# A head-mixing stage rewritten as one block, with its experts summed from PSUM by VectorE

### Which function is being tuned?

```python
def _L0_ffn_ref(x, gamma1, Wq, bq, Wdown, bdown, Wup, bup, Wo, bo, gamma2, Wg, bg, We):
    D, H, HD, L, E = 128, 16, 8, 64, 8
    b, t = (x.shape[0], x.shape[1])
    h = _rmsnorm(x, gamma1)
    q = (h @ Wq + bq).reshape(b, t, H, HD)
    kv = ((h @ Wdown + bdown) @ Wup + bup).reshape(b, t, H, 2 * HD)
    k, v = jnp.split(kv, 2, axis=-1)
    att = jnp.einsum('bthd,btgd->bthg', q, k) / np.sqrt(HD).astype(np.float32)
    att = jax.nn.softmax(att, axis=-1)
    out = jnp.einsum('bthg,btgd->bthd', att, v).reshape(b, t, D)
    x = x + (out @ Wo + bo)
    h2 = _rmsnorm(x, gamma2)
    gate = jax.nn.softmax(h2 @ Wg + bg, axis=-1)
    combined = jnp.einsum('btd,edf,bte->btf', h2, We, gate)
    return x + combined
...
    x = x + _L0_xattn_ref(_layernorm(x, axis=-1), ctx_512, ctx_512, ...)
    x = x + _L0_ffn_ref(_layernorm(x, axis=-1), L0_ffn_gamma1, ...)
    x = x + _L1_xattn_ref(_layernorm(x, axis=-1), ctx_512, ctx_512, ...)
...
```

### What does the change do?

The three blocks become one. The moments are computed in it, next to the first weight products. Each tile has buffers and semaphores of its own; all engines take the products of both tiles first, then both softmaxes, and so on. The attention scores, a copy of half of the queries, a second copy of some exponentials and the unnormalised output lie in PSUM, where VectorE reads and writes them. GpSimd multiplies 8 heads of queries instead of 9 and 11 or 12 heads of values instead of 10. The gate's maximum goes into the exponential as its bias, and ScalarE sums the exponentials. The experts' products are taken after the gate's product in four halves, and VectorE multiplies each expert's output by its gate, straight from PSUM, and adds it to a running sum (16 operations); ScalarE's scaling into SBUF and the reduction are gone.

The removed lines of the two large blocks are those of the kernel above; the declarations of the tiles and semaphores are left out.

```diff
@@ moments @@
-def moments(nc, g, name, ahead, rms=False):
+def moments(nc, g, name, ahead):
...
@@ head_mix_ffn @@
+    MULTIPLIED, POOLED = 8, (11, 12)
...
-            moments(nc, g, name + "m", ahead, rms=True)
...
-            MULTIPLIED, POOLED = 9, 10
...
-        with ExitStack() as c1:
...
+        ps_t, ps_q, ps_u, ps_y = ([pb(f"ps_{n}{k}", [P, 512]) for k in range(2)] for n in "tquy")
+        att = lambda t: ps_u[t][:, D:3 * D]
+        o_raw = lambda t: ps_u[t][:, D:2 * D]
+        q_here = lambda t: ps_y[t][:, D:D + (H - MULTIPLIED) * DH]
+        e_here = lambda t: ps_y[t][:, 2 * D:2 * D + (H - POOLED[t]) * H]
+        logits = lambda t: ps_y[t][:, 3 * D:3 * D + E]
+        experts = (ps_t, ps_q)
...
+        def products(t, h0, h1):
+            k = qkv[:, t, D:C3].rearrange("p (h d) -> p h d", d=2 * DH)[:, None, :, 0:DH].broadcast_to([P, h1 - h0, H, DH])
+            return prod[:, t, :].rearrange("p (h k d) -> p h k d", h=H, k=H)[:, h0:h1, :, :], k
+        def weighted(t, h0, h1):
+            v = qkv[:, t, D:C3].rearrange("p (k d) -> p d k", d=2 * DH)[:, None, DH:2 * DH, :].broadcast_to([P, h1 - h0, DH, H])
+            return prod2[:, t, :].rearrange("p (h d k) -> p h d k", h=H, d=DH)[:, h0:h1, :, :], v
...
+        block = c.enter_context(nc.Block())
+        @block.sync
+        def _(sp):
+            ahead.load(sp)
+        @block.tensor
+        def _(pe):
+            pe.wait_ge(w.arrived, w.all)
+            nc.tensor.matmul(ps_q[0][:, 0:2 * D], wdT[:, :], wup[:, :], start=True, stop=True).then_inc(folded, 1)
+            nc.tensor.matmul(ps_q[1][:, 0:C3], g.ones[0:1, :], brow[:, :], start=True, stop=False)
+            pe.wait_ge(ready, 1)
+            nc.tensor.matmul(ps_q[1][:, D:C3], bdb[:, :], wup[:, :], start=False, stop=True).then_inc(folded, 1)
+            for t in range(NT):
+                pe.wait_ge(z_done, t + 1)
+                nc.tensor.transpose(ps_t[t][:, 0:P], z[:, t, :], g.ident[:, :]).then_inc(z_turned, 1)
+            for t in range(NT):
+                pe.wait_ge(zT_done, t + 1)
+                pe.wait_ge(keys_copied, 1)
+                if t == 1:
+                    pe.wait_ge(bias_copied, 1)
+                nc.tensor.matmul(ps_q[t][:, 0:C3], zT[:, t, :], wqkv[:, :], start=True, stop=True).then_inc(qkv_mm, 1)
+            wq, wk, wv, wo_n = ahead.tiles("wq", "wk", "wv", "wo")
+            pe.wait_ge(ahead.arrived, ahead.all)
+            for h in range(H):
+                r = nc.tensor.matmul(ps_t[h // 8][:, h % 8 * DC:(h % 8 + 1) * DC], wq[:, h, :], wk[:, h, :], start=True, stop=True)
+            r.then_inc(next_fold, 1)
+            pe.wait_ge(qkv_done, NT)
+            pe.wait_ge(q_copied, NT)
+            for h in range(H):
+                r0, c0 = DC * (h % 2), h // 2 % 4 * D
+                r = nc.tensor.matmul(ps_q[h // 8][r0:r0 + DC, c0:c0 + D], wv[:, h, :], wo_n[:, h, :], start=True, stop=True)
+            r.then_inc(next_fold, 1)
+            def outputs(t):
+                pe.wait_ge(o_done, t + 1)
+                nc.tensor.transpose(ps_u[t][:, 0:P], o[:, t, :], g.ident[:, :]).then_inc(o_turned, 1)
+                nc.tensor.matmul(ps_y[t][:, 0:D], g.ones[0:1, :], bo[:, :], start=True, stop=False)
+                pe.wait_ge(oT_done, t + 1)
+                nc.tensor.matmul(ps_y[t][:, 0:D], oT[:, t, :], wo[:, :], start=False, stop=True).then_inc(o_mm, 1)
+                pe.wait_ge(z2_done, t + 1)
+                nc.tensor.transpose(ps_u[t][:, 0:P], z2[:, t, :], g.ident[:, :]).then_inc(z2_turned, 1)
+                pe.wait_ge(z2T_done, t + 1)
+                nc.tensor.matmul(logits(t), z2T[:, t, :], wg[:, :], start=True, stop=True).then_inc(logit_mm, 1)
+            def half(t, k):
+                nc.tensor.matmul(experts[t][k][:, :], z2T[:, t, :], we[:, k * 512:(k + 1) * 512], start=True, stop=True).then_inc(expert_mm, 1)
+            outputs(0)
+            pe.wait_ge(next_folded, 1)
+            half(0, 0)
+            outputs(1)
+            pe.wait_ge(next_folded, 2)
+            half(1, 0)
+            half(0, 1)
+            half(1, 1)
+        @block.scalar
+        def _(act):
+            act.wait_ge(moments_done, NT)
+            nc.scalar.activation(g.std[:, :], g.mv[:, :, 1], ACT.Sqrt, bias=g.cols[:, 0:1]).then_inc(std_done, 1)
+            act.wait_ge(squares, 2)
+            nc.scalar.activation(g.rms[:, :], sq[:, :, 1], ACT.Sqrt, bias=g.cols[:, 6:7]).then_inc(rms_done, 1)
+            act.wait_ge(w.arrived, w.all)
+            for t in range(NT):
+                act.wait_ge(z_turned, t + 1)
+                nc.scalar.activation(zT[:, t, :], ps_t[t][:, 0:P], ACT.Copy, scale=gamma[:, 0:1]).then_inc(zT_done, 1)
+            def exponents(t):
+                act.wait_ge(centred, t + 1)
+                nc.scalar.activation(eatt[:, t, :], att(t), ACT.Exp, scale=DH ** -0.5).then_inc(exp_done, 1)
+                nc.scalar.activation(e_here(t), att(t)[:, POOLED[t] * H:], ACT.Exp, scale=DH ** -0.5).then_inc(exp_done, 1)
+            exponents(0)
+            act.wait_ge(next_fold, 1)
+            for k in range(2):
+                r = nc.scalar.activation(g.wqk[:, k * 8:(k + 1) * 8, :, :],
+                                         ps_t[k][:, :].rearrange("p (h c) -> p h c", c=DC)[:, :, None, :].broadcast_to([P, 8, 2, DC]),
+                                         ACT.Copy, scale=next_scale)
+            r.then_inc(next_folded, 1)
+            exponents(1)
+            act.wait_ge(next_fold, 2)
+            for k in range(2):
+                for j in range(2):
+                    part = slice(j * DC, (j + 1) * DC)
+                    r = nc.scalar.activation(g.wvo[part, 4 * k:4 * k + 4, j, :], ps_q[k][part, :].rearrange("p (s d) -> p s d", d=D), ACT.Copy)
+            r.then_inc(next_folded, 1)
+            root_ready(nc, g)
+            for t in range(NT):
+                act.wait_ge(o_turned, t + 1)
+                nc.scalar.activation(oT[:, t, :], ps_u[t][:, 0:P], ACT.Copy).then_inc(oT_done, 1)
+                act.wait_ge(z2_done, t + 1)
+                if t == 1:
+                    act.wait_ge(sq_done, 1)
+                nc.scalar.activation(sqr[:, :], z2[:, t, :], ACT.Square, accum_out=ms2[:, t:t + 1]).then_inc(sq_done, 1)
+                act.wait_ge(sq_done, t + 1)
+                nc.scalar.activation(rms2[:, t:t + 1], ms2[:, t:t + 1], ACT.Sqrt, bias=g.cols[:, 6:7], scale=1.0 / D).then_inc(rms2_done, 1)
+                if t == 0:
+                    act.wait_ge(z2_turned, 1)
+                    nc.scalar.activation(z2T[:, 0, :], ps_u[0][:, 0:P], ACT.Copy, scale=gamma2[:, 0:1]).then_inc(z2T_done, 1)
+            for t in range(NT):
+                act.wait_ge(ntop_done, t + 1)
+                nc.scalar.activation(eg[:, t, :], lraw[:, t, :], ACT.Exp, bias=ntop[:, t:t + 1], accum_out=gsum[:, t:t + 1]).then_inc(eg_done, 1)
+            root_ready(nc, g)
+        @block.gpsimd
+        def _(pool):
+            for t in range(NT):
+                pool.wait_ge(qkv_done, t + 1)
+                q = qkv[:, t, 0:D].rearrange("p (h d) -> p h d", d=DH)[:, 0:MULTIPLIED, None, :].broadcast_to([P, MULTIPLIED, H, DH])
+                out, k = products(t, 0, MULTIPLIED)
+                nc.gpsimd.tensor_tensor(out, q, k, ALU.mult).then_inc(prod_pool, 1)
+            for t in range(NT):
+                pool.wait_ge(exp_done, 2 * t + 1)
+                n = POOLED[t]
+                e = eatt[:, t, :].rearrange("p (h k) -> p h k", h=H)[:, 0:n, None, :].broadcast_to([P, n, DH, H])
+                out, v = weighted(t, 0, n)
+                nc.gpsimd.tensor_tensor(out, e, v, ALU.mult).then_inc(weighed, 1)
+            for t in range(NT):
+                pool.wait_ge(z2_done, t + 1)
+                nc.gpsimd.tensor_tensor(xz[:, t, :], g.x[:, t, :], z2[:, t, :], ALU.add).then_inc(xz_done, 1)
+        @block.vector
+        def _(dve):
+            for t in range(NT):
+                nc.vector.bn_stats(stats[:, t, :], g.x[:, t, :]).then_inc(stats_done, 1)
+            for t in range(NT):
+                dve.wait_ge(stats_done, t + 1)
+                nc.vector.bn_aggr(g.mv[:, t, :], stats[:, t, :]).then_inc(moments_done, 1)
+            dve.wait_ge(w.arrived, w.all)
+            nc.vector.tensor_copy(bdb[:, :], bdown[:, 0:1].broadcast_to([DC, P])).then_inc(ready, 1)
+            dve.wait_ge(std_done, 1)
+            nc.vector.reciprocal(g.rstd[:, :], g.std[:, :]).then_inc(rstd_done, 1)
+            dve.wait_ge(rstd_done, 1)
+            for t in range(NT):
+                nc.vector.tensor_scalar(z[:, t, :], g.x[:, t, :], g.mv[:, t, 0:1], g.rstd[:, t:t + 1], ALU.subtract, ALU.mult).then_inc(z_done, 1)
+            nc.vector.tensor_tensor(sq[:, :, 0], g.rstd[:, :], g.rstd[:, :], ALU.mult).then_inc(squares, 1)
+            dve.wait_ge(squares, 1)
+            nc.vector.tensor_tensor(sq[:, :, 1], sq[:, :, 0], g.mv[:, :, 1], ALU.mult).then_inc(squares, 1)
+            dve.wait_ge(folded, 1)
```

(109 more changed lines are left out.)

287 lines of the change are left out of this document (2 added, 285 removed).

### What did one profiled run look like?

How to read it: one execution, slowest core, us unless ns; L and a number is a source line. 1 busy time by engine, 2 the same in 40 slices (tenths; PEclk the granted TensorE clock), 3 DMA queues, 4 the chain that set the end, 5 groups by cost and what they waited for, 6 DMA issues and landing times. The chain is left out here.

```text
span 586.9 us, 10457 instructions; the slowest of 8 cores (582.1 to 586.9 us)
## 1 busy us (share of the span) xinstructions
PE 464.3 (79%) x3918; PEld 258.4 (44%) x3918; DVE 335.9 (57%) x720; ACT 311.6 (53%) x501; POOL 313.7 (53%) x239
## 2 busy tenths in 40 slices
PE   7799899548358899999999823276788897999586
PEld 5445445317212455555555422123455453545253
DVE  5788785238546755656653027433555787782374
ACT  5778788403351444545444403322565886987453
POOL 4999974026100387878779810021155999981034
PEclk9999999855566999999999955556797999999598
DMA  6200220050001000000000000000101001320000
GB/s 154 63 2 3 90 74 10 11 104 0 0 0 37 0 2 1 2 0 1 2 1 1 1 12 1 1 1 3 38 1 60 1 1 42 95 61 23 1 1 9
DMA packets 10108, 13.33 MB, mean 23 GB/s; under 512 B 3382, under 2 KB 5569, under 8 KB 9931
## 3 DMA queue, kind: packets, MB, share of 16 engines
q1 hardware_dynamic: 9899, 12.27, 7.6%
q10 hardware_dynamic: 160, 0.41, 0.3%
HBM read 12.54 MB, written 0.13 MB: 22 GB/s over the span
## 5 line engine op out<-in xcount | busy, mean ns | idle before, releaser
L749 DVE TENSOR_REDUCE a_mx<-a_ps_m 128x1 f32<-128x512 f32 x192 | 122.5, 684 | 33.2 <-PE a_ps_m L508 32.4
L636 ACT ACTIVATE a_prob<-a_ps_s 128x1024 f32<-128x1024 f32 (+1 forms) x112 | 105.1, 959 | 22.7 <-PE a_ps_s L465 19.7
L1386 DVE TENSOR_REDUCE a_mx<-a_ps_m 128x1 f32<-128x400 f32 (+1 forms) x128 | 68.7, 570 | 40.9 <-PE a_ps_m L1266 39.5
L1329 ACT ACTIVATE a_prob<-a_ps_s 128x1024 f32<-128x1024 f32 (+1 forms) x56 | 53.5, 962 | 52.1 <-PE a_ps_s L1243 51.9
L1436 POOL TENSOR_TENSOR a_sum_w<-a_sum_w,a_prob 128x1024 f32<-128x1024 f32 x32 | 75.2, 2350 | 8.7 <-ACT a_prob L1329 5.0
L508 PE MATMUL a_ps_m<-a_k,a_q 128*128 128x512 f16 (+1 forms) x256 | 69.8, 336 | 1.4 <-DVE a_mx L749 1.4
L465 PE MATMUL a_ps_s<-a_q,a_k 128*128 128x512 f16 (+1 forms) x208 | 63.2, 381 | 6.6 <-ACT a_prob L636 4.0
L485 PE MATMUL a_ps_o<-a_prob,a_v 128*9 128x128 f32 (+1 forms) x1664 | 54.5, 273 | 0.0
L1432 POOL TENSOR_TENSOR a_sum_w<-a_prob 128x1024 f32<-128x1024 f32 x8 | 18.8, 2346 | 65.6 <-ACT a_prob L1329 65.6
L1255 PE MATMUL a_ps_o<-a_prob,ctx_v 128*64 128x256 f32 (+1 forms) x416 | 48.7, 383 | 0.0
L485 PEld LDWEIGHTS a_ps_o<-a_prob,a_v 128*9 128x9 f32 (+1 forms) x1664 | 40.7, 90 | 16.9 <-issue 16.5
(11 more groups left out here) (373 smaller groups left out, 828.1 us busy)
## 6 DMA issues: line engine op xcount, KB each, us to landing
a_raw_w<-in_f_wg SPq DMA_DIRECT2D x7, 256.0 KB, 3.8
a_raw_w<-in_f_wu SPq DMA_DIRECT2D x7, 256.0 KB, 3.1
a_raw_w<-in_f_wd SPq DMA_DIRECT2D x7, 256.0 KB, 3.0
weights<-in_f_we SPq DMA_DIRECT2D x1, 512.0 KB
weights<-in_a_wq SPq DMA_DIRECT2D x1, 512.0 KB, 5.7
weights<-in_a_wo SPq DMA_DIRECT2D x1, 512.0 KB, 7.8
weights<-in_f_w SPq DMA_DIRECT2D x2, 256.0 KB, 2.7
ctx_v<-in_ctxV SPq DMA_DIRECT2D x1, 416.0 KB, 5.7
```

The lines of the kernel that those rows point to most:

```text
L636: nc.scalar.activation(prob[0:n, m % PB, 0:width], op["slot"][0:n, 0:width], ACT.Exp).then_inc(ex, 1)
L749: nc.vector.reduce_max(mx[:, op["par"], op["j"], op["piece"]:op["piece"] + 1], bank[:, 0:n], AX.X).then_inc(mr, 1)
L1329: nc.scalar.activation(prob[0:n, m % PB, 0:width], ps_s[m % SB][0:n, 0:width], ACT.Exp).then_inc(ex, 1)
L1386: nc.vector.reduce_max(mx[:, op["q"], op["j"], op["piece"]:op["piece"] + 1], ps_m[(op["count"]["mm"] - 1) % MB][:, 0:n], AX.X).then_inc(mr, 1)
```

### How fast was the old version?

| what | before |
| --- | --- |
| time, median of 3 runs | 587.93 us (587.78 to 590.1) |
| the profiled execution: its own time | 588.89 us |
| span of its slowest core (core 3), from the first to the last instruction | 586.9 us |
| spans of the 8 cores | 582.1 to 586.9 us |
| busy share of the span: TensorE matmul, VectorE, ScalarE, GpSimd | 79%, 57%, 53%, 53% |
| busy in 117 to 177.4 us, of 60.4 us: TensorE, VectorE, ScalarE, GpSimd | 31.6, 32.4, 18.6, 14.7 us |

### Did it help?

Run time went down by 3.4%.

The changed kernel took 568.72 us (median of 4 runs, 567.13 to 569.68); in the same comparison the kernel before took 587.86 us (587.77 to 590.1). The ratio is 0.966, 95% interval 0.963 to 0.968. The profiled execution took 569.12 us; its slowest core, core 7, has a span of 567.3 us.

A forecast was written before the change was run, and what follows sets the result against it. The prediction took a chain of short steps with waits, no engine near full, to bound the head-mixing stage. Start 7, middle 4 to 5 and experts 8 us less gave 19 to 20, less 1 for missed waits: 569 us, range 564.5 to 574.5.

The forecast's parts named there:

- The start comes 7 us earlier.: Start of the head-mixing stage: with the moments inside and transposes beside copies, GpSimd starts near 122 us, 7 us less.
- The sum: Whole head-mixing stage: the savings at start, middle and experts together, 19 to 20 us.
- the middle's end: Last sum of tile 1's attention half: expected at about 147 us instead of 158.41, folds included.
- The folds hold the middle up by 2 to 3 us.: Middle: the next stage's folds delay ScalarE's second exponential and tile 0's transpose by 2 to 3 us, included in the sum.
- the microsecond for missed waits: Whole stage: 1 us taken off the summed saving for waits the forecast had missed.
- VectorE is kept out of GpSimd's way.: Middle: VectorE no longer obstructs GpSimd; part of the sequence from 122 to about 147 us, 4 to 5 us less.
- Experts: 8 us less, 10 us in all.: Stage's end, last attention sum to last write: 10 us instead of 17.7, by logits first, no barrier, 16 sums.
- The clock's rise moves with the next stage.: Next stage: its granted clock starts at 0.53, reaches 1.00 ten us later, and this rise moves with the stage.
- The strongest way to the other side: Next stage: clock stays at 0.50 through 30 us of work, 24 us back, 593 us; slower by over 0.5%: 0.02.

### Why was the prediction right in the time, and where one of its terms was off?

**What made the kernel faster.** The stage, counted from its first instruction to the last write of x, went from 61.3 to 41.4 us in the traces, and the kernel from 587.86 to 568.72 us; the two profiled executions differ by 19.8 us, so that the gain lies in the stage. The main cause is that steps no longer stand in each other's way, neither in an engine's fixed order nor for GpSimd. Of the 20.0 us, 11.1 lie before the last addition of the attention and 8.9 behind it. Of the 11.1, only 0.7 were lost again when the moments were put back into a block of their own: the other 10.4 come from the order of the two tiles' work, the place of its operands and the smaller edits beside them. One reordering alone, both tiles' normalised x ahead of the first product, took 3.6 us out of the kernel before.

**What the gain consists of, by runs that took it apart.** The products: the kernel before computed z, the normalised x, of tile 1 behind tile 0's product, where GpSimd locked it out (2.62 us instead of 0.34), and tile 0's reduction, queued behind tile 1's product, started 7.9 us after the first product. Putting only both z ahead in the old kernel brought that to 4.4 us and the kernel to 584.63 us, 0.994 of before; it shortened the middle, from the first product to the last addition of the attention, from 29.4 to 25.8 us on every core, where the changed kernel has 25.3 on its slowest. With the operands in PSUM as well, the first reduction follows after 3.3 us. Moving just these operands back to SBUF in the new kernel made VectorE's product take 3.26 us instead of 1.22, and the stage 2.8 us longer. That they are not worth more there is due to the folding of the next stage's weights: where it holds nothing up, the middle is 28.1 us with these operands in SBUF and 21.4 with them in PSUM. The experts: putting only the logits' products ahead in the old kernel shortened the last part from 17.7 to 15.1 us (of the 2.7, some 0.6 by my estimate are a higher clock of the experts' products, which took 5.96 us instead of 7.47); putting only the old scaling and reduction into the new kernel lengthened it from 8.9 to 10.7. If these add up, the 4.3 us left of 8.9 (8.9 - 2.7 - 1.9) lie with the removed block boundary and to tile 0's first experts' products, which are taken while tile 1 is in its attention. These two were not separated. In the traces TensorE's next transposition starts 1.34 us after the last addition of the attention in the kernel before (159.75 us) and 0.34 in the changed one (147.70), so the boundary is 1.0 us of them. GpSimd's new share of the heads and the gate's maximum as a bias were not tested by themselves.

**"The start comes 7 us earlier."** As a date this was right: GpSimd's first attention product starts at 122.08 us instead of 129.06. As a gain of its own it was not. With the moments put back into a block of their own, the first product comes 4.5 us later but the last addition of the attention only 0.7 us, and the kernel takes 569.5 us on a somewhat slower chip, 0.966 of the kernel before like the changed one. In the changed kernel TensorE waits for the next stage's weights until 11.1 us after the stage's start (3.34 us idle), then folds them for 7.08 us, and ScalarE's copies of the result stand ahead of the second exponential. With the moments apart the fold begins 0.5 us after the first product instead of 3.9, without a wait, and the middle takes 21.4 us instead of 25.3; on the four cores where the fold still took 7.09 us it takes 21.9. The sum did not suffer, because the middle's end was dated with the folds in it (147, measured 147.36).

**"The folds hold the middle up by 2 to 3 us."** This is the term that was mis-sized: without the folding the stretch from the first product to the last addition took 21.4 us instead of 25.3, so the hold-up is 3.9 us on the slowest core (2.6 to 4.5 over the eight), and the kernel took 565.0 us. ScalarE's second exponential waited 3.2 us behind the copy of the folded queries, and the copy of tile 0's transposed output 3.6 us behind the folded values and a table load of 1.28 us; VectorE then stood 4.30 us in front of an addition, with tile 1's reduction, whose inputs were ready from 139.54 us, queued behind it until 142.00. The forecast gave the middle 25 us with 2 to 3 of folds in it, so 22 to 23 without them, and 21.4 were measured: the two errors have opposite signs and nearly cancel, which was luck. The stage became shorter by the 20 us of the sum, the kernel's median by 19.1, near the forecast 19 with the microsecond for missed waits taken off.

**"VectorE is kept out of GpSimd's way."** Right. With the operands in SBUF the second subtraction took 1.96 us instead of 0.43 and the products 3.26 instead of 1.22, each ending about its own length after GpSimd's, and GpSimd's last product took 4.64 us instead of 4.16. The z of the kernel before, with one input in SBUF, waited too (2.62 us). A reduction beside GpSimd takes its 2.28 us. The Trainium skill says the same, in the page SBUF — State Buffer, section "Who interferes with whom": "A DVE instruction with two SBUF inputs contends with a GpSimd instruction that reads SBUF", the loser blocks for the whole instruction, `tensor_scalar` can contend in a two-port mode, and `tensor_reduce` never does on trn2. In the traces the product with two SBUF inputs and the z waited for GpSimd as told, and the reduction did not; whether the z was in such a mode no run here shows.

**"Experts: 8 us less, 10 us in all."** From the last addition of the attention to the last write of x it took 8.9 us, 8.9 less (7.8 to 8.9 over the cores, where the kernel before took 15.4 to 17.8). Each of the 16 sums takes 0.34 us, but in a row they start every 0.26 us; nine of them ran while TensorE still took the second halves of the experts' products, and VectorE then waited 1.16 us for the last half.

**"The clock's rise moves with the next stage."** Right: the granted clock was 0.53 and 0.50 in that stage's first two stretches of 5 us and 0.95 in the third; before it was 0.50, 0.56 and 1.00. The strongest way to the other side, a clock at 0.50 for 30 us more (593 us), did not come about.

### What carries over to other kernels?

An interval won at the start of a stage counts at the end only if no transfer with a fixed arrival stands between: read where the next engine waits for a DMA, and put side work that hangs on it (here a fold of 7 us and 4.3 us of copies) behind the steps that the chain needs; that placement was not tried here, and what it could give back is at most the hold-up of 3.9 us. In an in-order engine, look for short instructions queued behind long ones of the other tile, and above all for VectorE operations with two SBUF inputs beside GpSimd: with one input in PSUM they run side by side. When the parts of a rewrite overlap, date the milestones one after another instead of adding up savings.

### What did the runs show of the hardware that I had not expected?

The same 32 products of the fold took 7.08 us in the changed kernel, 5.96 with the operands in SBUF, 6.64 with the old sum of the experts and 4.03 with the moments apart. From 7.2 to 11.0 us after the stage's start, where the fold is just about to begin or begins, TensorE was busy for 0.52, 1.00, 0.80 and 3.49 us, and its granted clock was 0.50, 0.84, 0.92 and 0.50; in the next 7 us it was 0.50 in the first kernel and up to 0.77 in the last. The level differs between the cores of one execution too: with the moments apart the 32 products took 4.0 to 4.2 us on four cores and 7.09 on the other four. So the clock can rise in a stretch with hardly any work and fall again during the work, or not rise at all, behind the same 7.2 us of weight products (6.89 us busy in each of the first three). No run here tells what decided it. It moved the fold by up to 3 us, and with the moments apart the end of the middle by 0.4 us.

A table load took ScalarE 1.28 us each time. The Trainium skill's page ScalarE: Activation LUTs, section "What ACT_TABLE_LOAD costs", states 1283 ns for the load and about 1380 ns more for a drain, 2.66 us in all. The load agrees; ahead of the square root no such drain is seen, as in the changed kernel the load starts at 139.12 us, 0.02 us after the copies end, and the next instruction at 140.41; here the measurement decides.
